# Agent tables loaded into x's room, v's group means one chunk earlier, residual norms at other chunks

### What does this kernel compute?

```
x: (32, 256, 56, 56) float32; 8 heads of 32 channels; 49 agents; 32 groups in each group norm
xn = gn(x)
q, k, v = group_norm(conv1x1(xn, w)) for each of the three
at = mean of q over 8 x 8 cells                              # 49 agents per head
agent_attn = softmax(at * scale @ k^T + pb1 + pb2)           # agents x 3136 positions
agent_v = agent_attn @ v
q_attn = softmax(q * scale @ at^T + ab1 + ab2)               # positions x agents
xo = q_attn @ agent_v + depthwise_3x3(v)
out = x + group_norm(conv1x1(xo, p_w))
```

### What was edited?

Agent tables 0 to 6 (the first group) are loaded into the columns of `X` that k's convolution has read, each when its chunk of k is done; tables 7 to 10 go to the four slots of `BIAS`, tables 11 to 13 to chunks 0 to 2 of `X`. Every table has a semaphore of its own. The next image's x is loaded in two parts, and query tables 2 and 1 stand between them. V's group-mean matmul is issued after q's first chunk, not its second. The residual norms of chunks 0 and 1 follow v's chunks 4 and 5 at the end of the image before, and the others follow q's chunks 0 to 4, one each. GpSimd adds the first two residuals before its wait for v's coefficients and the others after it. K's channel means on VectorE are taken before the last two biases of query chunk 0.

```diff
-RESIDUALS_AT = {0: (0,), 1: (1, 2), 2: (3,), 3: (4,), 4: (5,), 5: (6,)}
+RESIDUALS_AT = {c: c + 2 for c in range(CHUNKS - 2)}
...
-        b1_loaded = [Count(sem(f"agent_bias_loaded{j}"), (BLOCKS + 3 - j) // 4, unit=16) for j in range(4)]
+        b1_loaded = [Count(sem(f"agent_bias_loaded{n}"), 1, unit=16) for n in range(BLOCKS)]
...
+        def agent_table(n):
+
+            if CHUNKS <= n < CHUNKS + 4:
+                return BIAS[:, n - CHUNKS, :].rearrange("p (e n) -> p e n", e=IN_GROUP)
+            c = n if n < CHUNKS else n - CHUNKS - 4
+            return X[:, :, c * CHUNK:(c + 1) * CHUNK]
...
@@ sync: agent_bias, query_bias, image
-                    if n < 4:
-                        sp.wait_ge(sc_free.sem, sc_free.at(i, SUBS * (n // 2)))
+                    if n < CHUNKS:
+                        sp.wait_ge(cv_full.sem, cv_full.at(i, CV_K + 2 * (n + 1)))
+                    elif n < CHUNKS + 4:
+                        sp.wait_ge(sc_free.sem, sc_free.at(i, SUBS * ((n - CHUNKS) // 2)))
                     else:
-                        sp.wait_ge(unit_free.sem, unit_free.at(i, IN_GROUP * (n - 3)))
-                    sp.dma_start(BIAS[:, n % 4, :], b1_dram[n]).then_inc(b1_loaded[n % 4].sem, 16)
+                        sp.wait_ge(unit_free.sem, unit_free.at(i, IN_GROUP * (n - CHUNKS - 4 + 1)))
+                    sp.dma_start(agent_table(n), b1_dram[n].rearrange("p (e n) -> p e n", e=IN_GROUP)).then_inc(
+                        b1_loaded[n].sem, 16)
...
-                        sp.wait_ge(unit_free.sem, unit_free.at(i, UNITS - 2 * IN_GROUP * (2 - c)))
+                        sp.wait_ge(unit_free.sem, unit_free.at(i, UNITS // GROUPS + IN_GROUP * (4 if c == 1 else 2)))
...
                 query_bias(0)
-                for n in range(2):
+                for n in range(CHUNKS, CHUNKS + 2):
                     agent_bias(n)
                 if i:
                     results(i - 1)
                 store_v()
-                for n in range(2, 4):
+                for n in range(CHUNKS):
                     agent_bias(n)
-                for n in range(4, BLOCKS):
+                for n in range(CHUNKS + 2, BLOCKS):
                     agent_bias(n)
-                query_bias(1)
-                for c in range(CHUNKS):
-
-                    sp.wait_ge(cv_full.sem, cv_full.at(i, CV_K + 2 * (c + 1)))
+                sp.wait_ge(unit_free.sem, unit_free.at(i, UNITS // GROUPS))
+                for c in range(BLOCKS - CHUNKS - 4, CHUNKS):
                     load_x(min(i + 1, B - 1), c)
                 query_bias(2)
+                query_bias(1)
+                sp.wait_ge(unit_free.sem, unit_free.at(i, UNITS))
+                for c in range(BLOCKS - CHUNKS - 4):
+                    load_x(min(i + 1, B - 1), c)
...
@@ gpsimd: image
                 if i:
-                    results(i - 1)
+                    results(i - 1, range(2))
                 pool.wait_ge(gn_ab.sem, gn_ab.at(i, 1 + GN_V))
+                if i:
+                    results(i - 1, range(2, CHUNKS))
...
@@ scalar: image
                     if i:
-                        for r in RESIDUALS_AT.get(c, ()):
-                            norm_projection(i - 1, True, r)
+                        if c in RESIDUALS_AT:
+                            norm_projection(i - 1, True, RESIDUALS_AT[c])
...
                     for c in range(CHUNKS - LAG, CHUNKS):
                         next_v_out(c)
+                        if 0 <= c - (CHUNKS - 3) < 2:
+                            norm_projection(i, True, c - (CHUNKS - 3))
...
@@ vector: image
+                channel_means(last, ST)
                 add_query_bias(0, (2, 3))
-                norm_coefs(i, GN_K, 1 + GN_K, last, ST)
+                group_means(i, 1 + GN_K)
+                scale_and_shift(GN_K)
...
-                            dve.wait_ge(b1_loaded[b % 4].sem, b1_loaded[b % 4].at(i, b // 4 + 1))
+                            dve.wait_ge(b1_loaded[b].sem, b1_loaded[b].at(i, 1))
...
-                            in1=BIAS[:, b % 4, e * CHUNK:(e + 1) * CHUNK], scale=1.0, scalar=LOWEST,
+                            in1=agent_table(b)[:, e, :], scale=1.0, scalar=LOWEST,
...
@@ tensor: image
                     conv(i, CV_Q + 2 * c, 0, x_in(c))
-                    if c == 1:
+                    if c == 0:
                         group_stats(i, 1 + GN_V)
```

More of the change, by code:

```diff
@@ L529, in _, with results @@
                                        None, ALU.mult).then_inc(s_dwb, 1)
-            def results(i):
-                for c in range(CHUNKS):
+            def results(i, chunks):
+                for c in chunks:
                     pool.wait_ge(p_affine.sem, p_affine.at(i, c + 1))
```

### What did one profiled run look like?

One profiled execution on the slowest core, in us unless ns is written; L12 is line 12 of the kernel. 1 busy time (PEld: TensorE's weight loads), 2 busy tenths in 40 slices (PEclk: granted clock), 3 DMA queues, 4 the chain that ended last, 5 costly groups with the idle time before them and its releaser, 6 DMA issues.

```text
span 948.0 us, 17415 instructions; the slowest of 8 cores (916.0 to 948.0 us)
## 1 busy us (share of the span) xinstructions
PE 856.8 (90%) x6816; PEld 460.8 (49%) x6816; DVE 608.6 (64%) x1426; ACT 479.3 (51%) x887; POOL 385.4 (41%) x228
## 2 busy tenths in 40 slices
PE   7999989889999889899999988998899978899991
PEld 3555536544454444655545444564445434465540
DVE  0438766598368865559625976669836877556645
ACT  4733346456537234556444624555653723565644
POOL 1232201486805500247750640138680550127880
PEclk9999999899999877778899989999999989989996
DMA  9973267665406653764630665667440664658523
GB/s 277 361 243 86 78 192 211 139 163 121 134 1 194 179 160 120 202 147 107 146 99 0 214 160 194 199 155 178 112 143 1 206 168 152 191 151 191 141 48 136
DMA packets 59730, 144.64 MB, mean 153 GB/s; under 512 B 6064, under 2 KB 44720, under 8 KB 58496
## 3 DMA queue, kind: packets, MB, share of 16 engines
q1 hardware_dynamic: 59648, 143.52, 54.1%
HBM read 106.01 MB, written 37.49 MB: 151 GB/s over the span
## 4 chain that ended last, share of the span: by engine, by line
PE 60%; DVE 19%; ACT 6%; DMA 5%; issue 5%; POOL 4%; SPq 0%; ACTq 0%; DVEq 0%; POOLq 0%
PE conv L1146 27%; PE sum L1316 7%; PE turn L1234 5%; DVE sb_chunk_stats L800 3%; PE score L1223 3%; PE sum L1223 3%; PE turn L1297 3%; PE score L1188 3%; DMA sb_bias<-query_bias_table 2%; DVE sb_pooled_q L922 2%; DMA sb_bias<-agent_bias_table 2%; PE conv L1248 2%; ACT sb_scores L659 2%; POOL sb_scores L563 2%; DVE sb_scores L895 2%
## 5 line engine op out<-in xcount | busy, mean ns | idle before, releaser
L1146 PE MATMUL conv<-sb_x_norm,sb_weights 128*128 128x448 f32 x672 | 267.6, 555 | 1.3 <-ACT sb_q L613 1.3
L1146 PEld LDWEIGHTS conv<-sb_x_norm,sb_weights 128*128 128x128 f32 x672 | 129.7, 195 | 126.8 <-issue 121.4
L557 POOL TENSOR_TENSOR sb_scores<-sb_scores,sb_query_maxima 112x1568 f32<-112x1568 f32 x28 | 80.0, 2857 | 217.2 <-DVE sb_query_maxima L907 183.3
L613 ACT COPY sb_k_then_projection<-conv 128x448 f32<-128x448 f32 x112 | 59.6, 532 | 169.2 <-PE conv L1146 169.2
L563 POOL TENSOR_TENSOR sb_scores<-sb_scores,sb_query_sums 112x1568 f32<-112x1568 f32 x28 | 80.0, 2856 | 100.6 <-DVE sb_query_sums L1015 51.0
L583 POOL TENSOR_TENSOR sb_v_by_position<-sb_v_by_position 128x440 f32<-128x440 f32 (+1 forms) x96 | 108.7, 1132 | 10.6 <-POOL sb_v_by_position L583 0.4
L1316 PE MATMUL sum<-sb_v_by_position,sb_depthwise_diagonals 128*32 128x440 f32 (+1 forms) x1056 | 109.0, 559 | 0.0
L800 DVE BATCH_NORM_STATS2 sb_chunk_stats<-sb_k_then_projection 128x6 f32<-128x448 f32 x112 | 65.0, 618 | 49.7 <-ACT sb_k_then_projection L613 49.4
L1146 PE MATMUL conv<-sb_scores,sb_weights 128*128 128x448 f32 x224 | 93.9, 564 | 0.0
L895 DVE TENSOR_TENSOR sb_scores<-score,sb_bias 112x392 f32<-112x392 f32 x112 | 57.3, 554 | 55.5 <-PE score L1188 29.7
L537 POOL TENSOR_TENSOR sb_k_then_projection<-sb_k_then_projection,sb_scores 128x896 f32<-128x896 f32 x21 | 43.9, 2089 | 113.7 <-ACT sb_k_then_projection L624 93.1
(11 more groups left out here) (111 smaller groups left out, 1232.6 us busy)
## 6 DMA issues: line engine op xcount, KB each, us to landing
sb_v_by_position<-v_rows SPq DMA_DIRECT2D x132, 224.0 KB, 4.6
sb_bias<-agent_bias_table SPq DMA_DIRECT2D x56, 448.0 KB, 4.7
sb_bias<-query_bias_table SPq DMA_DIRECT2D x28, 686.0 KB, 7.1
sb_x_norm<-x SPq DMA_DIRECT2D x35, 448.0 KB, 10.0
v_rows<-sb_v_padded SPq DMA_DIRECT2D x32, 406.0 KB, 6.4
out<-sb_k_then_projection SPq DMA_DIRECT2D x28, 448.0 KB, 2.9
sb_scores<-x SPq DMA_DIRECT2D x21, 448.0 KB, 4.9
agent_bias_table<-sb_q SPq DMA_DIRECT2D x7, 448.0 KB, 13.7
```

Of the source, the lines that this page charges most:

```text
L557: pool.tensor_tensor(t2, t2, QM[0:SUB, c % 2, :].unsqueeze(2).broadcast_to([SUB, SUBS * HEADS, AGENTS]), ALU.subtract).then_inc(q_sub.sem, 1)
L613: act.copy(dst[:, t, c * CHUNK:(c + 1) * CHUNK], CV[(n + t) % 2][:, 0:CHUNK]).then_inc(cv_free.sem, 1)
L1146: last = pe.matmul(CV[(n + t) % 2][:, 0:CHUNK], WT[:, j, k, t * P:(t + 1) * P], rhs(k), start=(k == 0), stop=(k == HALVES - 1))
```

### How fast was the old version?

| | before |
|---|---|
| time, median of 3 (lowest, highest) | 981.46 us (968.07, 981.69) |
| the profiled execution: time, span of its slowest core | 949.82 us, 948.0 us |
| spans of the 8 cores | 916.0 to 948.0 us |
| granted TensorE clock, core 5 (the slowest) | 0.937 |
| TensorE busy | 856.8 us (90%) |
| VectorE, ScalarE, GpSimd busy | 608.6 (64%), 479.3 (51%), 385.4 us (41%) |

### What was predicted before the run?

The prediction took TensorE, busy 90% of the span, as the bound, so only its own waits counted. Group means 10, tables 5 and residual norms -3 summed to 12 us saved: 968 us, between 952 and 983.

### Did it help?

Faster: a run takes 5.5% less time than it did.

The changed kernel takes 921.75 us (median of 9 runs, 902.72 to 988.99); the kernel before, beside it, 967.31 us (10 runs, 945.55 to 1005.63). The ratio is 0.9454, 95% interval 0.9306 to 0.9602: 4 to 7% faster. The medians hold runs in which a die had a lower clock; the ratio leaves them out, and of the profiled execution (931.51 us) cores 4 to 7 are read here for the same reason.

What follows compares the result with a forecast made beforehand.

Steps and rivals of the forecast that it cites:

- no clear difference: Whole kernel: a time within 2% of the kernel before, chance 0.65; faster by over 2% had 0.27.
- The sum: TensorE's waits over four images: 10 us for group means plus 5 for tables minus 3 for residual norms, 12 us saved.
- the 15 us of waits in the sum: TensorE's waits to be removed: about 10 us by the group means and 5 us by the tables.
- The group means, 10 us in the sum: V's matmul after one chunk of q: VectorE's q chain starts 3 us earlier, at most 3 us an image saved.
- The residual norms, -3 us in the sum: ScalarE waits between copies of v's chunks, which can hold the convolution's two banks: 1 us lost in each of three images.
- The tables, 5 us in the sum: First group's agent tables: VectorE no longer waits for a slot refill, 5.5 us, seen by TensorE as 5.8; 5 counted.
- The feared side: Seven tables queued behind residuals and v's stores land about 9 us late per image: about 1005 us; over 2% slower, 0.08.
- the 13.6 us between the times of before: Whole kernel: times before the change already differ by 13.6 us, so much of the 12 us gain may drown.

### Why was the prediction wrong?

968 us was predicted, 12 us below the 981 us first measured before the change and with no clear difference as the likeliest outcome; the kernel took 921.75 us, a ratio of 0.9454 (0.9306 to 0.9602).

The main cause of the gain is that TensorE waits less, or no longer, at two kinds of places, the refill of agent tables (with the load of x behind it) and the statistics and normalisation of q, and that its clock is therefore hardly halved behind them any more. Put in alone, the tables and the order of loads gave a ratio of 0.9812, the group means and the residuals together 0.9828, both together 0.9621 (0.9577 to 0.9664), with K's channel means as before; its interval overlaps that of the whole change, and what lies between the two isn't explained by a run. About half of it is clock: with both together the mean core went from 932.1 us at a granted clock of 0.968 to 900.5 us at 0.986, and (1 - 0.968) x 932.1 - (1 - 0.986) x 900.5, an estimate of the time lost to the clock, is 17 of the 32 us. In the profiled executions, a core spent 44 us at half clock before (mean of the eight, the last 17 us of the kernel left out), 22 with the tables alone, 24 with the means and the residuals, and 6 with both.

- **The waits themselves were found.** Q's statistics, the query scores and the agents' scores were named as the places, and the waits there shrank or went: from 9.0 to 18.3 us for q's statistics on a core to 2.3 to 8.1, from 3.0 to 7.0 for the agents' scores to none.
- **The step that failed first: a wait was counted at its length.** The sum took 3 us an image for a wait of 3 us, and put the matmuls behind a wait at no change. On the cores compared, TensorE's idle time fell by 17 us, near the 15 us of waits in the sum (partly by luck, as the parts came out otherwise than predicted), and its busy time by 15.5 us, for which the sum had no term. Behind a wait of 4.20 us, 32 matmuls took 15.12 us, and 12.27 where TensorE hadn't waited; behind one of 2.94 us the granted clock was 0.50 for 13 us. Five more matmuls put into the wait for q's statistics, whose sums nobody reads, cut the time at half clock from 44 to 29 us and made the kernel 3.5 us faster. The Trainium skill (TensorE: Matmul & The Clock Gate, "Part 1: The HAM clock gate") says that the array's clock falls to 1.2 GHz after idling and comes back to 2.4 GHz under work; the trace agrees, with 0.50 against 1.00.
- **The group means, 10 us in the sum, were worth 2.4 us alone** (ratio 0.9975). The prediction had q's statistics and the query scores both fed by one VectorE chain that starts 3 us earlier; it left out that VectorE and GpSimd meet in it. Started 3 us earlier, VectorE's chain for q's coefficients ran beside GpSimd's normalisation of v, where operations of 0.17 us took up to 2.8 us, and grew from 5.4 to 8.8 us; on one core TensorE's wait for q's statistics fell from 16.1 to 2.3 us, and that for the query scores, which also stand behind GpSimd's normalisation of q, rose from 0.7 to 16.4. The Trainium skill (SBUF — State Buffer, "Who interferes with whom") says that VectorE and GpSimd share a port pair that, for some instructions of VectorE, one of them holds for a whole instruction while the other is blocked; the trace agrees for operations of 2 columns (2.68 us against 0.17).
- **The residual norms, -3 us in the sum, were worth +9 us alone** (ratio 0.9905) **and 16 us with the means** (0.9828; the product of the two, 0.9881, is near enough for the intervals not to settle whether they do more together). They were read as ScalarE's cost only. At their new places GpSimd's additions no longer run beside VectorE's chain for v's coefficients (3.6 us, 6.1 before), and v's normalisation ends earlier; with the means it ends 0.7 us ahead of VectorE's chain for q, not 2.1 us into it, and that chain takes 3.6 us and not 5.4. The agents for q are ready 2.2 us earlier in an image by the norms alone, 0.5 by the means alone and 4.4 by both.
- **The tables, 5 us in the sum, were worth 18 us** (ratio 0.9812). The wait was sized by VectorE's idle time (5.5 us); behind it lay stretches at half clock. And the load of x was left out of the sum: loaded in two parts, with the tables as before, it gave 5 us (ratio 0.9943), and TensorE's waits of 2.4 to 2.9 us inside the agents' sums were gone on seven of eight cores.
- **The feared side didn't come.** It was that the seven tables behind v's stores might land 9 us late in each image. They landed in time: VectorE waited for none, on any core. V's stores started earlier in the changed kernel (308.03 us in the second image, 314.07 before, core 0), but that isn't the reason: with the tables alone they started at 314.47 us, and VectorE waited for none either.
- **The spread was taken for noise.** The prediction held that much of the gain could drown in the 13.6 us between the times of before. But cores 0 to 3 of one execution of the kernel before lay between 916 and 945 us at clocks of 0.981 to 0.952, and cores 4 to 7 of the changed kernel lie between 895 and 903 us. Since the slowest of eight cores is measured, a wait that halves the clock on some cores in some images costs more than its mean: with the tables, the means and the residuals the mean core gained 32 us, and the kernel 34 to 36.

### What carries over to other kernels?

Where TensorE is busy 90% of the span, as here, price a wait as its length plus the stretch at half clock behind it: compare the time of the same matmuls behind a wait and without one, and the busy time of the same instructions on several cores. Before a small VectorE chain is moved, look at what GpSimd does in its new place; an operation of 2 columns that takes 2 us, and not 0.17, is the sign. A part that gains little alone (2.4 us here) may gain more beside another, so test pairs before a part is called useless.

### What did the hardware show beyond the expected?

- A VectorE operation on 128x2 takes 0.16 to 0.17 us alone; while GpSimd works on large operands, some take 1.4 to 2.8 us. On core 1 of the kernel before, one that was issued just behind an addition of GpSimd ended 0.02 us after it:

```profile
282.72 2.12 POOL L537 TENSOR_TENSOR sb_k_then_projection<-sb_k_then_projection,sb_scores 128x896 f32<-128x896 f32 x1 [0.92 <-ACT sb_k_then_projection L624]
...
282.92 1.94 DVE L830 TENSOR_TENSOR sb_squares<-sb_squares,sb_minus_half_variance 128x2 f32<-128x2 f32 x1
```

- TensorE stood still for up to 2.9 us inside a group of matmuls with no wait between them where the DMA engines were full (mean share 0.99 in the 13 us before, core 3), and with x loaded in two parts these waits were gone on seven of eight cores. That TensorE waited there for an instruction load isn't shown. The profile's instruction queue moved 0.90 MB in 55 packets over a core's span, 16 KB each.
